# Recommendation tower on one core: the turns of two batch tiles put on VectorE, 17 fields gathered and 22 looked up instead of 18 and 21

### What does this kernel compute?

```python
e = jnp.stack([tbl_0[ids[:, 0]], ..., tbl_38[ids[:, 38]]], axis=1)   # 512 x 39 x 64
gram = jnp.einsum('bfd,bgd->bfg', e, e)
row, col = jnp.triu_indices(39, k=1)
z = gram[:, row, col]                                               # 512 x 741
h = jnp.concatenate([z, dense_ctx], axis=1)                         # 512 x 757
h = jnp.maximum(h @ W_top1 + b_top1, 0.0)                           # 757 x 512
h = jnp.maximum(h @ W_top2 + b_top2, 0.0)                           # 512 x 256
y = h @ W_top3                                                      # 256 x 1
```

### What was edited?

- `GROUP_SIZES` goes from 8, 8, 2 to 8, 7, 2, so 17 fields are gathered and 22 looked up.
- The turns of tiles 2 and 3 are done on VectorE, in 32 x 32 squares straight from the gathered rows into `embT`, with no TensorE product and no copy out of PSUM. Those of tiles 0 and 1 stay on TensorE, with both copies on ScalarE.
- Six products of zeros ("fill") stand on TensorE between the gram of tile 1 and that of tile 2.
- Of the repacking, GpSimd no longer does half of tile 0, but SyncE; of tiles 1 and 2, ScalarE issues three blocks between its copies of layer 1.
- At the end, layer 2 and layer 3 of tiles 0 to 2 come right after the gram of tile 3, and layer 1 of tile 3 after them.
- For the first two looked-up fields VectorE compares before it subtracts; the first lot of ids is loaded ahead of the first table, on SyncE's queue.

```diff
-GROUP_SIZES = [8, 8, 2]
+GROUP_SIZES = [8, 7, 2]
+SQUARE = 32
+HOT_FIRST = 2
-         + hots(14, 16) + turns(1, 1) + hots(17, 17) + turns(1, 2) + hots(18, 20) + turns(2, 0)
-         + [("gram", 0), ("gram", 1)] + turns(2, 1, 2) + [("gram", 2)] + layer1_of(0) + layer1_of(1) + turns(3, 0)
-         + [("l1", 2, 0), ("l1", 2, 1)] + turns(3, 1) + [("l1", 2, 2)] + turns(3, 2) + [("l1", 2, 3)]
-         + [("gram", 3), ("l2", 0), ("l1", 3, 0), ("l1", 3, 1), ("l3", 0), ("l1", 3, 2), ("l1", 3, 3), ("l2", 1), ("l3", 1)])
+         + hots(14, 16) + turns(1, 1) + hots(17, 17) + turns(1, 2) + hots(18, 21) + turns(2, 0)
+         + [("gram", 0), ("gram", 1)] + turns(2, 1, 2) + fills(6) + [("gram", 2)]
+         + issue(1, 3) + [("l1", 0, 0)] + issue(1, 4) + [("l1", 0, 1)] + issue(1, 5) + [("l1", 0, 2), ("l1", 0, 3)]
+         + issue(2, 3) + [("l1", 1, 0)] + issue(2, 4) + [("l1", 1, 1)] + issue(2, 5) + [("l1", 1, 2), ("l1", 1, 3)]
+         + turns(3, 0) + layer1_of(2) + turns(3, 1, 2)
+         + [("gram", 3), ("l2", 0), ("l3", 0)] + layer1_of(3) + [("l2", 1), ("l3", 1)])
+TURNED_ON_PE = range(2)
...
             for t in range(TILES - 1):
                 repack(sp, t, 0, BLOCKS, repacked[t])
-                if t not in repacked_by_pool:
-                    repack(sp, t, 1, BLOCKS, repacked[t])
+                repack(sp, t, 1, BLOCKS if t == 0 else BLOCKS[:SHARED_BLOCKS[0]], repacked[t])
...
-                if t == 2:
-                    repack(pool, 0, 1, BLOCKS, repacked_by_pool[0])
...
+            def prepare_hot(s):
+
+                if s == 0:
+                    first_chunk_half()
+                if s >= HOT_FIRST:
+                    second_part(s)
+                compare(s)
+                if s < HOT_FIRST:
+                    second_part(s)
+                third_part(s)
+
+            def turn_on_dve(t, k):
+
+                dve.wait_ge(gathered[t][k], 16 * GROUP_SIZES[k])
+                at, n = GROUP_AT[k], GROUP_SIZES[k]
+                first = DIM * emb_row(t, k, 0)
+                for q in range(TILE // SQUARE):
+                    h, b = divmod(SQUARE * q, HALF)
+                    rows = emb[SQUARE * q:SQUARE * (q + 1), first:first + DIM * n]\
+                        .rearrange("b (f e d) -> b f e d", e=DIM // SQUARE, d=SQUARE)
+                    for e in range(DIM // SQUARE):
+                        d = DIM * h + SQUARE * e
+                        ins = nc.vector.transpose(embT_bf[d:d + SQUARE, t, b:b + SQUARE, at:at + n].rearrange("d b f -> d f b"),
+                                                  rows[:, :, e, :])
+                ins.then_inc(turned_by_dve, 1)
...
             def gram(t):
...
+                pe.wait_ge(turn_out, 2 * len(PE_TURNS))
+                if t not in TURNED_ON_PE:
+                    pe.wait_ge(turned_by_dve, GROUPS * (t + 1) - len(PE_TURNS))
```

More of the change, by code:

```diff
@@ L101, in turns, with fills, issue @@
     return [("turn", u, k) for k in groups]
-STEPS = (hots(0, 5) + turns(0, 0) + hots(6, 8) + turns(0, 1) + hots(9, 10) + turns(0, 2) + hots(11, 13) + turns(1, 0)
-         + hots(14, 16) + turns(1, 1) + hots(17, 17) + turns(1, 2) + hots(18, 20) + turns(2, 0)
-         + [("gram", 0), ("gram", 1)] + turns(2, 1, 2) + [("gram", 2)] + layer1_of(0) + layer1_of(1) + turns(3, 0)
-         + [("l1", 2, 0), ("l1", 2, 1)] + turns(3, 1) + [("l1", 2, 2)] + turns(3, 2) + [("l1", 2, 3)]
-         + [("gram", 3), ("l2", 0), ("l1", 3, 0), ("l1", 3, 1), ("l3", 0), ("l1", 3, 2), ("l1", 3, 3), ("l2", 1), ("l3", 1)])
+SHARED_BLOCKS = range(3, REPACKS)
+def fills(count):
+    return [("fill",)] * count
+def issue(t, at):
+    return [("issue", t, at)]
+STEPS = (hots(0, 5) + turns(0, 0) + hots(6, 8) + turns(0, 1) + hots(9, 10) + turns(0, 2) + hots(11, 13) + turns(1, 0)
+         + hots(14, 16) + turns(1, 1) + hots(17, 17) + turns(1, 2) + hots(18, 21) + turns(2, 0)
[5 more added lines that the diff above has]
+TURNED_ON_PE = range(2)
 TURNS = [step[1:] for step in STEPS if step[0] == "turn"]
+PE_TURNS = [turn for turn in TURNS if turn[0] in TURNED_ON_PE]
 assert sorted(TURNS) == [(u, k) for u in range(TILES) for k in range(GROUPS)]
 assert [s[1] for s in STEPS if s[0] == "hot"] == list(range(HOTS))
+assert sorted(s[1:] for s in STEPS if s[0] == "issue") == [(t, at) for t in range(1, TILES - 1) for at in SHARED_BLOCKS]
 def group_pairs(k):
@@ L120, in emb_row @@
     n = group_pairs(k)
[L121 to L138, removed]
+    return t * GATHER_FIELDS + GROUP_AT[k] + (2 * (i % n) + i // n if t in TURNED_ON_PE else i)
 def batch_pairs(q):
@@ L243, in dlrm_kernel @@
         turned = sem("turned")
-        turn_out = [sem("turn_out_act"), sem("turn_out_dve")]
+        turn_out = sem("turn_out")
+        turned_by_dve = sem("turned_by_dve")
         gram_done = [sem("gram_done_a"), sem("gram_done_b")]
@@ L247, in dlrm_kernel @@
         repacked = [sem(f"repacked{t}") for t in range(TILES)]
-        repacked_by_pool = {t: sem(f"repacked_by_pool{t}") for t in (0, TILES - 1)}
+        repacked_by_act = [sem(f"repacked_by_act{t}") for t in range(TILES)]
+        repacked_by_pool = sem("repacked_by_pool")
         l1_done = sem("l1_done")
@@ L307, in load_table @@
                       .then_inc(table_in[s % RING], 16)
+            load_ids_lot(sp, 0)
             load_table(0)
-            load_ids_lot(sp, 1)
             load_table(1)
@@ L345, in _ @@
                         ).then_inc(gathered[t][k], 16)
-                if t == 2:
-                    repack(pool, 0, 1, BLOCKS, repacked_by_pool[0])
-            repack(pool, TILES - 1, 1, BLOCKS, repacked_by_pool[TILES - 1])
+            repack(pool, TILES - 1, 1, BLOCKS, repacked_by_pool)
         def take_turned(copy, eng, t, k, e, done):
-            turn = TURNS.index((t, k))
+            turn = PE_TURNS.index((t, k))
             eng.wait_ge(turned, turn + 1)
@@ L377, in third_part, with second_part @@
                                         ALU.subtract).then_inc(parts_made, 1)
-            def prepare_hot(s):
+            def second_part(s):
                 i, kc = s % RING, KC[s]
@@ L384, in prepare_hot, with first_chunk_half, compare @@
                                         ALU.subtract).then_inc(second_made, 1)
[L385 to L391, removed]
+            def first_chunk_half():
+                dve.wait_ge(first_row_made, 1)
+                dve.wait_ge(ids_lot_in[0], 16)
+                nc.vector.tensor_scalar(chunk_of[:, 0, 1, :], ids_all[0:TP, 0, 0, :],
+                                        first_row[:, KC_KINDS.index(KC[0]), 1:2], None, ALU.add).then_inc(first_chunk_made, 1)
+                dve.wait_ge(first_chunk_made, 1)
+            def compare(s):
+                kc = KC[s]
                 dve.wait_ge(chunk_of_made, 2 * s + 1)
@@ L398, in prepare_hot @@
                 ins.then_inc(hot_made, 1)
-                if s > 0:
-                    third_part(s)
+            def prepare_hot(s):
[20 more added lines that the diff above has]
+                ins.then_inc(turned_by_dve, 1)
             nc.vector.memset(h1[:, 0, :], 0.0).then_inc(warm_zeros, 1)
@@ L405, in _ @@
                     prepare_hot(step[1])
-                elif step[0] == "turn" and odd_on_dve(*step[1:]):
-                    take_turned(nc.vector.tensor_copy, dve, step[1], step[2], 1, turn_out[1])
+                elif step[0] == "turn" and step[1] not in TURNED_ON_PE:
+                    turn_on_dve(*step[1:])
                 elif step[0] == "gram":
@@ L456, in _ @@
             act.dma_start(idx[:, :], ids).then_inc(ids_in, 16)
-            load_ids_lot(act, 0)
+            load_ids_lot(act, 1)
             act.wait_ge(first_row_made, 1)
@@ L472, in _ @@
                 elif step[0] == "turn":
[L473 to L476, removed]
+                    if step[1] in TURNED_ON_PE:
+                        for e in range(2):
+                            take_turned(copy, act, step[1], step[2], e, turn_out)
+                elif step[0] == "issue":
+                    repack(act, step[1], 1, BLOCKS[step[2]:step[2] + 1], repacked_by_act[step[1]])
                 elif step[0] == "gram":
@@ L479, in _ @@
                     if step[1] == TILES - 1:
-                        repack(act, TILES - 1, 0, BLOCKS[LATE_BLOCKS:], repacked[TILES - 1])
+                        repack(act, TILES - 1, 0, BLOCKS[LATE_BLOCKS:], repacked_by_act[TILES - 1])
                 elif step[0] == "l1":
@@ L495, in look_up @@
                 pe.wait_ge(hot_made, s + 1)
+                if s < HOT_FIRST:
+                    pe.wait_ge(table_in[i], 16 * len(TABLE_PIECES))
                 at = 256 * (s % HOT_SET)
@@ L509, in turn @@
             def turn(t, k):
-                n = TURNS.index((t, k))
+                n = PE_TURNS.index((t, k))
                 if n == 0:
@@ L514, in turn @@
                 if n >= TURN_RING:
-                    pe.wait_ge(turn_out[0], act_turns(n - TURN_RING))
-                    if dve_turns(n - TURN_RING):
```

(24 more changed lines are left out.)

### What did one profiled run look like?

One profiled execution on the slowest core, in us unless ns is written; L12 is line 12 of the kernel. 1 busy time (PEld: TensorE's weight loads), 2 busy tenths in 40 slices (PEclk: granted clock), 3 DMA queues, 4 the chain that ended last, 5 costly groups with the idle time before them and its releaser, 6 DMA issues.

```text
span 133.6 us, 4524 instructions
## 1 busy us (share of the span) xinstructions
PE 126.9 (95%) x1944; PEld 115.1 (86%) x1944; DVE 80.5 (60%) x173; ACT 69.2 (52%) x131; POOL 83.6 (63%) x90
## 2 busy tenths in 40 slices
PE   5999999999999999999999999589999999997993
PEld 2379999898999989989998998579999999757691
DVE  1799999999999999999600778580000245500000
ACT  4269387667959548458123777471222456412222
POOL 1677777778778888887777789778778500270000
PEclk9999999999999999999999999999999999999999
DMA  3898787857868683759945115233332100050000
GB/s 122 278 335 242 230 237 213 262 102 263 246 181 276 174 263 66 199 125 334 332 60 167 29 34 139 71 79 76 88 74 56 28 1 5 0 134 5 0 0 1
DMA packets 11890, 18.46 MB, mean 138 GB/s; under 512 B 3986, under 2 KB 5560, under 8 KB 11870
## 3 DMA queue, kind: packets, MB, share of 16 engines
q1 hardware_dynamic: 8866, 15.00, 35.8%
q0 software_dynamic: 2688, 2.81, 10.7%
q10 hardware_dynamic: 316, 0.36, 0.9%
HBM read 16.37 MB, written 0.00 MB: 123 GB/s over the span
## 4 chain that ended last, share of the span: by engine, by line
PE 90%; ACT 2%; DMA 2%; SPq 2%; issue 1%; DVE 1%
PE gram_ps L503 46%; PE wide_ps L563 19%; PE gram_ps L542 10%; PE gram_ps L593 5%; PE wide_ps L542 4%; PE turn_ps L522 3%; DMA zT<-last_gram 2%; SPq L265 2%; ACT embT L414 2%; PE gram_ps L577 1%; PE turn_ps L585 1%; DVE last_gram L368 0%; ACT hot_words L414 0%; DVE h L402 0%; ACT h L448 0%
## 5 line engine op out<-in xcount | busy, mean ns | idle before, releaser
L342 POOL DMA_INDIRECT emb<-tbl,idx x72 | 76.9, 1068 | 24.9 <-issue 21.6
L503 PE MATMUL gram_ps<-hot_words,shared 125*64 125x256 bf16 x1116 | 62.3, 273 | 0.0
L503 PEld LDWEIGHTS gram_ps<-hot_words,shared 125*64 125x64 bf16 x1116 | 60.4, 110 | 1.3 <-issue 0.7
L396 DVE TENSOR_SCALAR hot_words<-chunk_of 125x1024 bf16<-125x1024 f16 x93 | 34.6, 433 | 0.1
L433 ACT ACTIVATE chunk_of<-shared,first_row 125x512 f16<-125x512 int32 x41 | 26.8, 712 | 7.9 <-DMA shared<-ids_hot 7.7
L563 PEld LDWEIGHTS wide_ps<-zT,w_sb 128*128 128x128 f32 x224 | 25.5, 192 | 2.7 <-issue 1.5
L563 PE MATMUL wide_ps<-zT,w_sb 128*128 128x128 f32 x224 | 26.2, 276 | 1.4 <-ACT hot_words L414 0.7
L358 DVE COPY embT<-turn_ps 64x256 f32<-64x256 f32 (+1 forms) x12 | 4.5, 379 | 24.5 <-PE turn_ps L522 24.3
L414 ACT ACTIVATE embT<-turn_ps 64x256 f32<-64x256 f32 (+1 forms) x36 | 13.5, 375 | 9.0 <-PE turn_ps L522 8.4
L383 DVE TENSOR_TENSOR shared<-shared 125x512 f32<-125x512 f32 (+1 forms) x21 | 15.5, 736 | 2.7 <-DMA shared<-tbl 2.6
L441 ACT ACTIVATE h<-wide_ps,b_sb 128x128 f32<-128x128 f32 x16 | 5.9, 367 | 19.4 <-PE wide_ps L563 19.4
(11 more groups left out here) (28 smaller groups left out, 48.9 us busy)
## 6 DMA issues: line engine op xcount, KB each, us to landing
shared<-ids_hot SPq DMA_DIRECT2D x9, 512.0 KB, 5.1
shared<-tbl SPq DMA_DIRECT2D x12, 224.0 KB
shared<-tbl SPq DMA_DIRECT2D x9, 280.0 KB
w_sb<-w SPq DMA_DIRECT2D x7, 256.0 KB
emb<-tbl,idx POOLq DMA_INDIRECT x72, 2.5
shared<-ids_hot SPq DMA_DIRECT2D x2, 256.0 KB
w_sb<-w SPq DMA_DIRECT2D x1, 512.0 KB
shared<-tbl SPq DMA_DIRECT2D x12, 26.0 KB
```

Source lines behind the costliest of these rows:

```text
L342: pool.indirect_dma_start(out=emb[:, DIM * row:DIM * (row + 1)], out_offset=None, in_=tables[ORDER[GROUP_AT[k] + i]], in_offset=bass.Indir ...
L396: ins = nc.vector.tensor_scalar(hot[:, s % AHEAD, k:kc:kc // 2, :], chunk_of[:, s % AHEAD, :, :], float(k), None, ALU.is_equal)
L503: ins = nc.tensor.matmul(gram_ps[g % 2][DIM * h:DIM * h + DIM, at:at + 256].rearrange("d (t b) -> d t b", t=TILES), upper[:, i, a, k, :, 1 ...
```

### What were the times without the change?

| | before |
|---|---|
| median of 3 runs | 136.68 us (136.14 to 137.05) |
| the profiled execution | 135.44 us |
| its span in the trace | 133.6 us |
| TensorE busy | 126.9 us (95%) |
| VectorE busy | 80.5 us (60%) |
| ScalarE busy | 69.2 us (52%) |
| GpSimd busy | 83.6 us (63%) |
| granted TensorE clock | 1.00 in 39 of the 40 slices and 0.9 or more in all |

### Faster or slower?

Run time went up by 7.0%.

The kernel takes 145.69 us (median of 4 executions, 144.97 to 146.03) against 136.41 us before (4 executions): a ratio of 1.0701, 95% interval 1.0646 to 1.0756. The profiled execution took 145.75 us, with a span of 143.9 us, 10.3 us longer than the span before. The medians differ by 9.3 us: the profiled execution of before took 135.44 us, 1.0 us less than its median.

The account below looks back on a forecast made before the run. The prediction took TensorE to bound the kernel nearly everywhere and summed 136.7 + 3.3 + 2.5 - 1.0 - 0.3 + 0.3 = 141.5 us. As transposes may overlap a little, it forecast 141.2 us, range 139.3 to 143.2.

Parts of the forecast that it names:

- TensorE sets the pace, so add its pieces and the new holes.: Nearly the whole kernel: TensorE bounds it and waits for no gather, so its pieces and new holes price the change.
- The 22nd looked-up field costs 3.3 us.: Lookups: 1,250 more rows are 60 more TensorE products, plus 3.3 us; VectorE's 3.8 us share fits its idle time.
- A transpose of 7 fields takes 0.35 us, one of 2 fields 0.2 us, 4.4 us in all; a hole of 5 us, plus 2.5 us.: Between gram 1 and gram 2: TensorE waits 5 us for VectorE's copy and transposes instead of 2.35 us, plus 2.5 us.
- The six products of zeros lie inside the hole.: Between gram 1 and gram 2: the fills lie inside TensorE's wait for VectorE, with no term of their own.
- the strongest way to end level: Lookups and transposes: hidden waits, 1 us from the new order, transposes at half cost; about 137.5 us; chance within 1% 0.08.
- Minus 1.0 us in layer 1 and minus 0.3 us at the end, plus 0.3 us for ScalarE's repack issues.: Tile 3's turns leave layer 1, minus 1.0; layer 3 fills the repacking wait, minus 0.3; late repack issues, plus 0.3 us.
- Without waits at the start and with transposes at half the estimate, about 137.5 us.: Lookups and transposes: waits for VectorE hidden, new order saves 1 us, transposes cost half; 137.5 us, chance within 1% 0.08.

### Why the kernel got slower, and where the prediction went wrong

The prediction had the direction right and half the size: it said plus 4.5 us, to 141.2 us, and the medians went from 136.41 to 145.69 us, plus 9.3 us.

**Main cause: TensorE waits 6.6 us with nothing to do for VectorE's transposes of tile 2, and then works at half its clock.** From the end of gram 1 to the start of gram 2 it is 8.0 us where it was 2.35 us, and gram 2 then takes 7.8 us instead of 5.4 us up to layer 1. Together that is 8.0 of the 10.3 us by which the profiled span grew. With tile 2 turned on TensorE again, without the six products of zeros and with all else of the change left in, the kernel took 138.8 and 139.6 us in the two executions where the clock stayed up, and 141.8 and 141.9 us in the two where it did not. The gathers of tile 2 were the same there, so they were not what TensorE waited for.

Step by step:

- *"TensorE sets the pace, so add its pieces and the new holes."* Right for its pieces and for where the holes are: TensorE still has 83% of the chain, and the loss lies in the pieces and holes that were named, and at the start.
- *"The 22nd looked-up field costs 3.3 us."* Right in size: from the first turn to gram 0 it became 3.4 us longer, and VectorE's extra work did fit into its idle time. What was not seen is that it also relieves the gathers: with 18 fields gathered the kernel took 143.4 us, only 2.3 us less, since VectorE then waited 4.4 us for tile 2's first group and came late to gram 0's copies.
- *"A transpose of 7 fields takes 0.35 us, one of 2 fields 0.2 us, 4.4 us in all; a hole of 5 us, plus 2.5 us."* This is the step that failed. They measured 578 and 288 ns, 7.1 us in all with the gaps between them, and the hole was 8.0 us, plus 5.65 us. The estimate was scaled from subtractions, which write contiguously; the transposes write single words at a stride of 39. With both sides contiguous a transpose of 8 fields took 434 ns, with that write 642 ns. The contiguous figure is what the subtractions give (680 ns for 512 elements and 811 ns for 640 make 1.02 ns an element and 156 ns fixed, 418 ns for 256). Their figures for 7 and 2 fields are 385 and 222 ns, 4.9 us in all, so 0.5 us of the miss is the prediction's own scaling, and the rest goes with the scattered write (measured for 8 fields, inferred for 7 and 2). No row of the kernel before could have shown it: the nearest, VectorE's copies into the same `embT`, took 429 ns for 256 elements a partition, about the subtractions' price, but they write up to four neighbouring words at a time:

```profile
L358 DVE COPY embT<-turn_ps 64x256 f32<-64x256 f32 x8 | 3.4, 429 | 23.6 <-PE turn_ps L522 23.5
```

- The Trainium skill's page "SBUF — State Buffer", section "Door 1: The DMA port swizzle", states that accesses within one 16-byte line run at full bandwidth and that "each access that crosses to a new line pays a penalty". The runs agree: the write at 156 bytes' distance cost 208 ns more for 256 elements, while a read in runs of 128 bytes cost 1 ns more.
- *"The six products of zeros lie inside the hole."* True, and they ended 6.6 us ahead of gram 2. A second thing failed here: nothing in the prediction priced a lower clock, and that is a term of 2.0 to 2.3 us. The granted clock was 0.50 for the first 3.2 us of gram 2. With 34 products of zeros instead of 6 the clock stayed at 1.00, gram 2 took 5.8 us instead of 7.8 us up to layer 1, and the kernel took 143.4 us.
- The Trainium skill's page "TensorE: Matmul & The Clock Gate", section "What's actually happening", says that "the default state is throttled, and activity releases the throttle". The trace agrees: 0.50 behind the idle hole, 1.00 behind the filled one of the same length.
- *The start.* The sum had no term for it; the new order of comparisons and subtractions stood only in the strongest way to end level, as a gain of 1 us. It cost time instead: the profiled execution reached the first turn 0.66 us later than before. Before, VectorE subtracted while it waited for the first ids; now it idles up to 5.35 us and does these subtractions behind the first comparisons, so the third field's matrix is ready only at 13.66 us. With the old order back, TensorE ran without a wait from 7.69 us, and the kernel took 145.1 us. The chain shows the gain; the times alone don't separate it, and averaged over the kernels of each kind it is nearer 0.4 us.
- *"Minus 1.0 us in layer 1 and minus 0.3 us at the end, plus 0.3 us for ScalarE's repack issues."* The first measured 0.99 us. The end, from gram 3's last product on, gained 0.76 us; no experiment took that part apart. Nothing in layer 1 waited for a repack: its 168 products ran in one piece of 19.0 us.
- *"Without waits at the start and with transposes at half the estimate, about 137.5 us."* By its own terms, 1 us and half of 4.4 us off 141.2 us, this comes to 138.0 us. Neither condition held.

With tile 2 on TensorE, 18 fields gathered and the old start, all at once, the kernel was level with the one before (0.998, interval 0.994 to 1.003), and took 135.0 and 135.3 us in the two executions in which the clock stayed up. So those three parts are the whole net loss. What the change keeps besides them gains about 1 us in these two executions, and loses it again where the clock falls.

Why a gap of 3.5 us between gram 1 and gram 2 cost the clock in some executions and not in others (a mean below 1.00 in two of four with tile 2 alone undone, in eight of ten with all three parts undone) is open; with 8.0 us and six products of zeros all four were below 1.00, with 34 none. The kernel before, with 2.35 us there, had a mean of 0.975 or 0.987 in three of the 24 executions timed beside the experiments; where in the kernel its clock fell is not recorded.

### What carries over to other kernels?

Moving work from a busy engine to an idle one only pays where the busy one has something else to do meanwhile: tile 3's turns, moved under layer 1, gave their 1.0 us; tile 2's, needed at once, cost 5.65 us. When an operation has no row of its own, take its price from a row with the same access pattern, not with the same number of elements; where there is no such row, as here, let the range say so. And price a hole on TensorE twice: once for its length, and once for the work behind it at the lower clock (2.0 to 2.3 us here), which products of zeros gave back when they lasted until the wait ended (34) and not when they ended 6.6 us before (6).

### What did the hardware show?

- A transpose of eight 32 x 32 squares of floats on VectorE: 434 ns contiguous, 642 ns with a write at a stride of 39 words, 435 ns with a read that skips every other 32 words.
- The transposes of tile 2's groups, beside GpSimd's gathers, and of tile 3's, behind the last gather, cost the same: 12.36 us (5.24 + 7.12) and 12.41 us for 24 each. The gathers were no burden to them.
- TensorE's granted clock was 0.50 behind 6.6 us of idle time in the profiled execution; the means of all four executions (0.965 to 0.976) fit that. Behind a stretch of 3.5 us with five short transposes in it, it stayed up in some executions and fell in others.
